# Weight preparation of a hybrid Mamba/attention layer: loads moved from the GpSimd queue with a cast to the SyncE queue in float32

**Profiler page.** How to read it: one execution, slowest core, us unless ns; L and a number is a source line. 1 busy time by engine, 2 the same in 40 slices (tenths; PEclk the granted TensorE clock), 3 DMA queues, 4 the chain that set the end, 5 groups by cost and what they waited for, 6 DMA issues and landing times.

```text
span 6597.8 us, 35018 instructions; the slowest of 8 cores (6502.0 to 6597.8 us)
## 1 busy us (share of the span) xinstructions
PE 2661.1 (40%) x8941; PEld 959.7 (15%) x9120; DVE 3259.9 (49%) x3060; ACT 1437.5 (22%) x2794; POOL 390.7 (6%) x204
## 2 busy tenths in 40 slices
PE   2333224232242332322222004979334433447978
PEld 1100001000010000100000001434111111113433
DVE  0267783577855778648885301011455565552111
ACT  0133331233322333223331022121101000101120
POOL 0000000000000000000000110000022223220000
PEclk8655557555566555565556556889666666667989
DMA  6500004100021000110002794313200000001314
GB/s 104 82 13 13 2 0 77 34 13 5 0 46 35 13 8 0 29 48 0 0 0 48 110 125 73 72 37 72 38 0 0 0 0 0 0 7 35 74 41 113
DMA packets 691333, 226.15 MB, mean 34 GB/s; under 512 B 680122, under 2 KB 680253, under 8 KB 687552
## 3 DMA queue, kind: packets, MB, share of 16 engines
q1 hardware_dynamic: 555552, 168.14, 11.2%
q0 software_dynamic: 135584, 55.76, 7.6%
HBM read 241.73 MB, written 37.88 MB: 42 GB/s over the span
## 4 chain that ended last, share of the span: by engine, by line
DVE 35%; PE 29%; DMA 11%; ACT 10%; issue 9%; DVEq 4%; POOL 1%; ACTq 1%; SPq 0%; POOLq 0%; PEldq 0%
DVE AR L734 18%; PE ps L966 7%; PE ps L936 7%; ACT AR L712 5%; DVE AR L1102 4%; PE ps L472 3%; DVEq L58 3%; DVE AR L1138 3%; PE ps L1165 2%; DVE AR L513 2%; PE ps L308 2%; PE ps L1069 2%; DMA AR<-w 2%; PE ps L611 1%; POOL AR L1151 1%
## 5 line engine op out<-in xcount | busy, mean ns | idle before, releaser
L758 PE MATMUL ps<-AR 128*128 128x512 bf16 x1004 | 510.1, 608 | 1946.4 <-DVE AR L750 1946.4
L734 DVE TENSOR_TENSOR_SCAN AR<-AR 128x1024 bf16<-128x1024 f32 x512 | 1173.3, 2292 | 135.0 <-ACT AR L718 123.6
L712 ACT ACTIVATE AR<-AR 128x511 f32<-128x511 f32 x1024 | 674.2, 705 | 1.4 <-issue 1.1
L936 PE MATMUL ps<-AR 128*128 128x512 bf16 x2008 | 496.2, 410 | 117.5 <-DVE AR L343 111.4
L973 DVE TENSOR_SCALAR AR<-ps,AR 128x1024 f32<-128x1024 f32 x32 | 43.0, 1344 | 904.4 <-PE ps L966 904.4
L1165 PE MATMUL ps<-AR 128*128 128x512 bf16 x512 | 220.6, 586 | 635.7 <-POOL AR L1151 608.7
L966 PE MATMUL ps<-AR 128*128 128x512 bf16 x2007 | 461.8, 392 | 13.2 <-DMA AR<-w2s 10.7
L750 DVE TENSOR_TENSOR AR<-AR 128x1024 bf16<-128x1024 bf16 x512 | 354.3, 692 | 125.4 <-issue 125.4
L758 PEld LDWEIGHTS ps<-AR 128*128 128x128 bf16 x1024 | 70.0, 104 | 2377.4 <-issue 2377.4
L308 PE MATMUL ps<-X,AR 128*128 128x512 f32 x256 | 137.3, 698 | 652.7 <-ACT AR L298 578.3
L743 ACT ACTIVATE AR<-AR 128x2 f32<-128x2 bf16 x512 | 104.6, 204 | 1351.2 <-DVEq L63 1351.2
(11 more groups left out here) (95 smaller groups left out, 2260.8 us busy)
## 6 DMA issues: line engine op xcount, KB each, us to landing
AR<-w1s SPq DMA_DIRECT2D x128, 256.0 KB, 3.0
AR<-w2s SPq DMA_DIRECT2D x32, 1024.0 KB, 6.6
AR<-ip_bf SPq DMA_DIRECT2D x96, 256.0 KB, 2.9
AR<-bc_hbm SPq DMA_DIRECT2D x4, 4096.0 KB, 13.8
AR<-op_bf SPq DMA_DIRECT2D x24, 512.0 KB, 4.4
X<-x_fm SPq DMA_DIRECT2D x1, 8192.0 KB, 29.4
AR<-in_proj_w POOLq DMA_DIRECT2D x32, 256.0 KB, 5.2
ip_bf<-AR SPq DMA_DIRECT2D x32, 256.0 KB, 2.7
```

The costliest lines, as they stand in the source:

```text
L712: nbase=nbase: e.activation(out=dec_all[gb][:, n, 1:TQ], in_=dt[b][:, 1:TQ], func=AF.Exp, scale=av[:, dd, nbase + n:nbase + n + 1]))
L734: e.tensor_tensor_scan(out=h_all[hb].rearrange("p a b -> p (a b)"), data0=dec_all[gb].rearrange("p a b -> p (a b)"), data1=inp_all[ib].rea ...
L758: e.matmul(self.bank(b, TQ), self.ident[:], hc_all[hb][:, n, :], start=(ng == 0 and n == 0), stop=(ng == NG - 1 and n == G - 1)),
L936: e.matmul(self.pair(4 + 2 * b, TH)[:, a:bnd], w1b[b][:, k, :], xn[:, k, a:bnd], start=(k == 0), stop=(k == 7)),
```

**Timings so far.**

- time, median of 2: 6528.35 us (6524.76 to 6531.94)
- time of the profiled execution: 6599.34 us
- span of its slowest core (core 6): 6597.8 us
- spans of all its cores: 6502.0 to 6597.8 us
- busy: TensorE, VectorE, ScalarE, GpSimd: 40%, 49%, 22%, 6%
- preparation, first load issued to next stage's first work: 3583.96 to 4012.23 us
- first load issued for w1, w2, w1T, w2T: 3583.96, 3685.04, 3747.41, 3896.38 us
- TensorE idle before its first weight load of the FFN: 437.48 us

**Reference program.**

```python
x = x + mamba(layernorm(x))
x = x + ffn(layernorm(x))
x = x + attn(layernorm(x))      # over the 16 heads of a token, in this kernel
x = x + ffn(layernorm(x))       # the same weights again

def ffn(x, w1, b1, w2, b2):     # w1 [4096, 1024], w2 [1024, 4096], float32
    def _binarize(w):
        alpha = mean(abs(w), axis=1, keepdims=True)
        return alpha * sign(w)
    h = gelu(einsum('bsd,hd->bsh', x, _binarize(w1)) + b1)
    return einsum('bsh,dh->bsd', h, _binarize(w2)) + b2
```

**Change tried.** The loads of all four passes go from GpSimd's queue to SyncE's. They no longer cast: the landing tiles are float32, twice as large. The two sign passes get separate buffers for input (float32) and output (bf16), shared by w1T and w2T. Loads and stores of the sign passes are now both issued by SyncE, in program order: load of block m, wait for its sign, store of block m, load of block m+1. The waits for all earlier transfers between the passes go.

```diff
 # the two passes of means
-                    r.wait("gp", "c_ve", red_done[b])
-                ddone = r.op("gp", lambda e, m=m, b=b, wname=wname,
+                    r.wait("sp", "c_ve", red_done[b])
+                else:
+                    r.wait("sp", "c_ve")
+                ddone = r.op("sp", lambda e, m=m, b=b, wname=wname,
                              stage=stage:
                      e.dma_start(out=stage[b],
                                  in_=d[wname][m * 128:(m + 1) * 128, :]),
-                     inc=dsem("gp", b), inck=16)[dsem("gp", b)]
-                r.wait("ve", dsem("gp", b), ddone)
+                     inc=dsem("sp", b), inck=16)[dsem("sp", b)]
+                r.wait("ve", dsem("sp", b), ddone)
...
 # the two passes of signs
-        sg1 = [self.view(SBASE + 16448 + i * 8 * 128 * 2, BF16, [128, 8, 128])
+        sgi = [self.view(o_sg + i * 32 * 128 * 4, F32, [128, 32, 128])
                for i in (0, 1)]
-        sg2 = [self.view(SBASE + 16448 + 4096 + i * 32 * 128 * 2, BF16,
+        sgo = [self.view(o_sg + 2 * 32 * 128 * 4 + i * 32 * 128 * 2, BF16,
                          [128, 32, 128]) for i in (0, 1)]
...
-                if m >= 2:
-                    r.wait("gp", dsem("sp", b), st_done[b])
-                ddone = r.op("gp", lambda e, m=m, b=b, wname=wname, sg=sg:
-                     e.dma_start(out=sg[b],
+                if st_done[b]:
+                    r.wait("sp", dsem("sp", b), st_done[b])
+                    r.wait("sp", "c_act", sg_done[b])
+                ddone = r.op("sp", lambda e, m=m, b=b, wname=wname, nk=nk:
+                     e.dma_start(out=sgi[b][:, 0:nk, :],
                                  in_=d[wname][:, m * 128:(m + 1) * 128]
                                  .rearrange("(k p) f -> p k f", p=128)),
-                     inc=dsem("gp", b), inck=16)[dsem("gp", b)]
-                r.wait("act", dsem("gp", b), ddone)
-                if m >= 2:
+                     inc=dsem("sp", b), inck=16)[dsem("sp", b)]
+                r.wait("act", dsem("sp", b), ddone)
+                if st_done[b]:
                     r.wait("act", dsem("sp", b), st_done[b])
-                r.op("act", lambda e, b=b, sg=sg: e.sign(out=sg[b],
-                                                         in_=sg[b]))
-                ca = r.inc("act", "c_act")
-                r.wait("sp", "c_act", ca)
+                r.op("act", lambda e, b=b, nk=nk: e.sign(
+                    out=sgo[b][:, 0:nk, :], in_=sgi[b][:, 0:nk, :]))
+                sg_done[b] = r.inc("act", "c_act")
+                r.wait("sp", "c_act", sg_done[b])
                 st_done[b] = r.op(
                     "sp", lambda e, m=m, b=b, sname=sname, nk=nk:
                     e.dma_start(out=d[sname][:, m * 128:(m + 1) * 128]
                                 .rearrange("(k p) f -> p k f", p=128),
-                                in_=sg[b]),
+                                in_=sgo[b][:, 0:nk, :]),
                     inc=dsem("sp", b), inck=16)[dsem("sp", b)]
         r.barrier()
```

More of the change, by code:

```diff
@@ L825, in _ffn_prep @@
         r, d = self.r, self.dram
-        stage = [self.view(SBASE + i * 1024 * 2, BF16, [128, 1024]) for i in (0, 1)]
-        red = self.view(SBASE + 2 * 1024 * 2, F32, [128, 1])
+        o_st = SBASE
+        red = self.view(o_st + 2 * 4096 * 4, F32, [128, 1])
         red_done = [0, 0]
[L829 to L837, removed]
+        for wname, aout, nb, nw, inv in (
+                ("w1", self.al1_t, 32, 1024, 1.0 / 1024.0),
+                ("w2", self.al2_t, 8, 4096, 1.0 / 4096.0)):
+            stage = [self.view(o_st + i * nw * 4, F32, [128, nw])
+                     for i in (0, 1)]
+            red_done = [0, 0]
             for m in range(nb):
@@ L856, in _ffn_prep @@
                 r.drain("ve")
-        sg1 = [self.view(SBASE + 16448 + i * 8 * 128 * 2, BF16, [128, 8, 128])
+        o_sg = o_st + 2 * 4096 * 4 + 64
+        sgi = [self.view(o_sg + i * 32 * 128 * 4, F32, [128, 32, 128])
                for i in (0, 1)]
-        sg2 = [self.view(SBASE + 16448 + 4096 + i * 32 * 128 * 2, BF16,
+        sgo = [self.view(o_sg + 2 * 32 * 128 * 4 + i * 32 * 128 * 2, BF16,
                          [128, 32, 128]) for i in (0, 1)]
[L861 to L866, removed]
+        r.wait("sp", "c_ve")
@@ L867, in _ffn_prep @@
+        st_done = [0, 0]
+        sg_done = [0, 0]
+        for wname, sname, nk, nb in (("w1T", "w1s", 8, 32),
+                                     ("w2T", "w2s", 32, 8)):
             for m in range(nb):
                 b = m % 2
-                if m >= 2:
-                    r.wait("gp", dsem("sp", b), st_done[b])
-                ddone = r.op("gp", lambda e, m=m, b=b, wname=wname, sg=sg:
-                     e.dma_start(out=sg[b],
+                if st_done[b]:
[3 more added lines that the diff above has]
+                     e.dma_start(out=sgi[b][:, 0:nk, :],
@@ L881, in _ffn_prep @@
-                ca = r.inc("act", "c_act")
-                r.wait("sp", "c_act", ca)
+                r.op("act", lambda e, b=b, nk=nk: e.sign(
+                    out=sgo[b][:, 0:nk, :], in_=sgi[b][:, 0:nk, :]))
+                sg_done[b] = r.inc("act", "c_act")
+                r.wait("sp", "c_act", sg_done[b])
                 st_done[b] = r.op(
-                    "sp", lambda e, m=m, b=b, sname=sname, sg=sg:
+                    "sp", lambda e, m=m, b=b, sname=sname, nk=nk:
                     e.dma_start(out=d[sname][:, m * 128:(m + 1) * 128]
```

**Predicted.** The prediction took round trips of transfers, not an engine, to bound the preparation stage. Its terms, +46 (w1T signs) + 16 (w2T signs) - 9 (means), gave +53 us, all on the path: 6580 us, range 6500 to 6650.

**Effect.** Run time went up by 0.89%.

The changed kernel took a median of 6607.43 us (6578.37 to 6736.2, 36 runs) beside 6562.67 us (6516.16 to 6687.3, 35 runs) for the kernel before on the same chips. These medians contain executions in which one half of the chip ran slower; without them the ratio is 1.0089, with a 95% interval of 1.0066 to 1.0112: slower by 0.9%, 58 us when put on the 6528.35 us of before, with 43 to 73 us as the interval.

The account below looks back on a forecast made before the run.

Parts of the forecast that it names:

- No engine bounds this stage; round trips of transfers do: Weight preparation, 428 us: TensorE idle throughout, VectorE and ScalarE mostly waiting for a transfer to land.
- Signs of w1T: Sign pass over 32 w1T blocks: lost overlap makes a block 6.1 us instead of 4.65, +46 us.
- Signs of w2T: Sign pass over 8 w2T blocks: load 12, sign 3.6, handoff and issue 0.7, so 16.3 us a block, +16 us.
- Means: Passes of means of w1 and w2: two-buffer pattern kept, loads land sooner; 5 us off w1, 4 off w2.
- The way to the other side: Preparation: loads without cast land much faster; w1T breaks even, w2T saves 15 us, means 30, for 6483 us.

**Why the prediction was right, and which of its terms were not.**

**The main cause, as measured.** The change makes the kernel 0.9% slower because the loads of the two sign passes lost their overlap. One in-order queue now issues load, waits for the sign, issues the store, and only then the next load; a w1T block takes 6.3 us instead of 4.9 (passes of 201.0 and 155.2 us over 32 blocks; all pass times here are medians over the eight cores of one profiled execution). Two runs show it from both sides. The changed kernel with only the order of issue altered, so that two float32 loads are in flight, took 0.9934 (0.9892 to 0.9977) of the time before, and its w1T pass fell from 201.0 to 113.9 us. The kernel before with only one wait added, so that its casting loads ran one at a time, took 1.0141 (1.0032 to 1.025), and its w1T pass rose from 155.2 to 210.8 us. Float32 tiles and the shared queue are not what costs: with one load at a time in both kernels they were faster by 10 us in that pass, with two in flight by 41 us, part of which may come from the separate output buffers.

The forecast was 6580 us, 53 us above the 6528 of before; measured were 58 us (43 to 73). Its range of 6500 to 6650 us also held no change at all, so the terms say more about it than the range. Point by point:

- *"No engine bounds this stage; round trips of transfers do": right for the changed kernel, likely for the one before.* After the change DMA packets take 52% of the DMA engines' time in the w1T pass, and its timeline runs load, sign, store and next load, one after the other. In the kernel before, GpSimd's loads waited for the landing of the store two blocks earlier (7.0 us of each 9.2), also a round trip. Its packets took 87% of the engines' time there (62.2% casting loads, 24.6% stores), but that is no sign of a limit, since the same sum reached 122.5% in its w2T pass. How far its transfers held one another up is not shown.
- *Signs of w1T, +46 us by load 4.3 + sign 1.06 + handoff 0.7 a block: right, its closeness in part by luck.* The parts hold: load 4.4, sign 1.06, 0.13 from the sign's end to the store's issue and 0.5 on to the load's. But 6.1 us a block make 195 us, and the pass took 201.0; the base of 149 us was that of the slowest core, where the median is 155.2. The two misses of 6 us cancel in the measured +45.8. On the slowest cores alone, 149.0 and 203.5 us, it is +54.5.
- *Signs of w2T, +16 us by a load of 12 us: a little low.* The load was right (11.8), and the block of 16.3 us nearly (133.1 us over 8 blocks are 16.6). The base of 114 us was taken from the slowest core, on which the times of the first load and of the next stage's first work give 115.9; the median of the eight cores is 109.5. The difference of the medians is +23.6.
- *Means, −9 us since "the means keep their two-buffer pattern": wrong.* Measured +1.5, which is within the variation between executions. This is the step that failed. The new branch for the first two blocks makes them wait for all of VectorE's increments recorded so far, and by the time block 1 is recorded these contain the reduction of block 0. So the second load of each pass starts only when the first block has been reduced. With both first loads issued together and nothing else altered, the two passes took 147.0 us instead of 158.1, and 9 of these 11 us came from w2's pass. That is 9.6 below the 156.6 of before, near the forecast of 9 for the pattern that the prediction believed it read, but not by its terms. Measured on VectorE, that kernel is below the one before by 10.8 us in w1's pass, where 5 were forecast, and by 4.1 in w2's, where 4 were (a second execution of the passes of before differed by 3.3 and 1.5 us). About 4.4 us are then lost again in a way that the prediction left out: the first w1T load now waits for the last reduction of w2, while before it was issued while that reduction (4.42 us) ran.
- *The way to the other side, a gain in spite of the serial order if loads landed in 3 and 8 us: it did not occur*, since they landed in 4.4 and 11.8 us, and w1's blocks took 2.8 us each (89.1 us over 32) and not 2.3.

Both mis-sized terms erred to the same side: the stage grew by 67 us where 53 were forecast. The whole kernel came nearer to the forecast, with 58 us, and that nearness is partly luck; its interval of 43 to 73 holds both numbers.

The Trainium skill, DMA: Bandwidth & Descriptors, section "Anatomy of one DMA — SWDGE (gpsimd) path", says, of the path that GpSimd uses, that the DMA engines do not wait on semaphores and that any wait happens on the issuing sequencer before dispatch. The traces show the same on SyncE's path: SyncE issues each w1T load about 0.5 us behind the store that waited for the sign, and the run with another order of issue on the same queue cut the block to 3.5 us. The same page, section "Issuing engines are not separate DMA queues", holds that issuing from several engines saves only the time of initiating a transfer. The waits ahead of the transfers come on top of that: the second issuing engine of the kernel before let loads go out while stores waited for a sign, and making those loads wait too added 56 us to its w1T pass. It does not take a second engine to have this: with the order changed on the single queue the pass took 113.9 us. Whether float32 loads issued by a second engine would have done as well was not tried.

**What to carry to other kernels.**

When loads and stores move onto one queue, write out the order of waits in that queue first: a load placed behind a store that waits for the compute makes double buffers useless, however fast each transfer is. Here the order of issue alone was the cure, and no further queue was needed: put the load of block m+2 behind the store of block m. And a wait for "everything so far" recorded inside a loop grows with the loop; take the count ahead of it, or the first buffers fill one after the other.

**What the runs showed of the hardware that was not expected.**

- The pieces of a casting load are recorded as longer than those of a float32 load of twice the bytes. By the queue rows of the w1T pass a casting piece took 62.2% x 16 x 146 us / 33088 = 44 ns of an engine and a stored piece 24.6% x 16 x 146 / 32206 = 18 ns. After the change the mean of loads and stores, half of each, was 51.8% x 16 x 195 / 63698 = 25 ns; if a store still took 18, a float32 load piece of 512 bytes took about 33 ns (an estimate from these rows; the records of the 512-byte pieces themselves have a mean of 33.4 ns). The whole loads land in this order too, one at a time: 4.7 and 4.4 us for w1T, 14.8 and 11.8 for w2T. How much of the 44 ns keeps an engine from other work is not shown, since the records of two queues overlap: before, in the w2T pass, they summed to 122.5% of the engines' time.
- The time to issue is not fixed. A store of 1 MB in 4096 pieces took SyncE 0.37 us to issue when the load ahead of it had landed and, in the run with two float32 loads in flight, 2.6 to 6.9 us when a w2T load was still under way, and it held back the load behind it.
- Reduction and sign took the same time on bf16 and float32 input: 1.22 and 4.42 us on VectorE, 1.06 and 3.62 us on ScalarE.
- Before the change, cores 2 to 5 spent some 161 us in w1T and 106 in w2T, cores 0, 1, 6 and 7 some 149 and 115, nearly the same in sum (all from one profiled execution). After it, w1T was within 197.5 to 203.5 us on all cores. In the kernel before with serial loads the same four cores were the long ones in w2T, 143 to 157 us beside 133 to 137. Why is open.
